# Layer 2 attention: probabilities turned by VectorE and transfers instead of TensorE

## The diff under test

Each head's 10 blocks are turned by one VectorE transpose that turns 32x32 squares, from SBUF to SBUF; 16 transfers per unit, each of 32 partitions with 2,560 contiguous bytes, then put the squares into their rows. SyncE issues 14 of them and ScalarE two; of the last unit each issues eight. The values product runs one unit later and in 20 products of 128 columns instead of 8 of 128 to 512. ScalarE copies the heads' result, output products add up over a sequence's 8 pairs in bank 6, and x is added to once per sequence. The reciprocals are taken in three parts; two of them stand between the two halves of the rotation. GpSimd rotates after its four normalizations.

```diff
-        FILLS = [[(0, 0, t) for t in range(4)], [(1, 0, t) for t in range(4)],
...
+        CHUNKS = 20
+        MOVES = [(i, j) for i in range(4) for j in range(4)]
+        ACT_MOVES = 2
...
-        v_tok = [tmp_sb(f"v_tok{i}", [128, TB, 128]) for i in range(3)]
+        v_tok = [tmp_sb(f"v_tok{i}", [128, TB, 128]) for i in range(4)]
         soft = [tmp_sb(f"soft{i}", [128, 2, 1280]) for i in range(2)]
-        softT = tmp_sb("softT", [128, len(FILLS) * 512])
+        turned = [tmp_sb(f"turned{i}", [128, 4, CHUNKS, 32]) for i in range(2)]
+        softT = [tmp_sb(f"softT{i}", [128, 4, CHUNKS, 32]) for i in range(2)]
...
-        def att_transpose(pe, u, f):
...
+        def att_values(pe, u):
+            pe.wait_ge(sem(f"chunks_moved{u % 2}"), 16 * len(MOVES) * (u // 2 + 1))
+            pe.wait_ge(sem("proj_read"), 3 * u + 3)
+            if u:
+                pe.wait_ge(sem("pv_read"), u)
+            for t in range(TB):
+                for jc in range(t + 1):
+                    for hd in range(2):
+                        lo, c = 64 * hd, 10 * hd + TILE_AT[t] // 128 + jc
+                        last = pe.matmul(bank[7][lo:lo + 64, 128 * t:128 * t + 128], v_tok[u % 4][:, jc, lo:lo + 64],
+                                         softT[u % 2][:, :, c, :], start=(jc == 0), stop=(jc == t))
+            last.then_inc(sem("pv_raw"), 1)
...
+            pe.matmul(bank[6][:, :], att_wo[:, p, :], head_out[u % 2][:, :], start=(p == 0), stop=(p == PAIRS - 1)) \
...
+            for s in range(-2, UNITS + 2):
+                if 0 <= s + 1 < UNITS:
+                    att_scores(pe, s + 1)
+                if s + 2 < UNITS:
+                    att_project(pe, s + 2, 2)
+                if 0 <= s - 2:
+                    att_output(pe, s - 2)
+                if s + 3 < UNITS:
+                    att_project(pe, s + 3, 0)
+                    att_project(pe, s + 3, 1)
...
+                if 0 <= s - 1 < UNITS:
+                    att_values(pe, s - 1)
...
+        def move(queue, u, i, j):
+
+            queue.dma_start(softT[u % 2][32 * j:32 * j + 32, i, :, :], turned[u % 2][32 * i:32 * i + 32, j, :, :]) \
+              .then_inc(sem(f"chunks_moved{u % 2}"), 16)
+
+        def att_sp(sp):
+            for u in range(UNITS):
+                sp.wait_ge(sem("p_turned"), 2 * u + 2)
+                if u >= 2:
+                    sp.wait_ge(sem("pv_raw"), B + u - 1)
+                for i, j in MOVES[ACT_MOVES:] if u + 1 < UNITS else MOVES[0::2]:
+                    move(nc.sync, u, i, j)
...
+            for s in range(-2, UNITS + 2):
+                score = 0 <= s + 1 < UNITS
+                if 0 <= s < UNITS:
+                    norm(s, 1, 3)
+                    norm(s, 1, 2)
+                if 0 <= s - 2:
+                    heads(s - 2)
                 if score:
-                    att_exp(act, u + 1, 3, 0)
-                if work:
-                    transposed(u, 0)
...
+                    att_exp(act, s + 1, 3, 0)
+                if s + 2 < UNITS:
+                    values(s + 2)
                 if score:
...
+                    att_exp(act, s + 1, 1, 0)
+                    att_exp(act, s + 1, 3, 1)
+                    att_exp(act, s + 1, 1, 1)
+                    norm(s + 1, 0, 3)
+                    att_exp(act, s + 1, 2, 0)
+                    att_exp(act, s + 1, 0, 0)
+                    norm(s + 1, 0, 2)
+                if 0 <= s < UNITS - 1:
+                    act.wait_ge(sem("p_turned"), 2 * s + 2)
+                    if s >= 2:
+                        act.wait_ge(sem("pv_raw"), B + s - 1)
+                    for i, j in MOVES[:ACT_MOVES]:
+                        move(nc.scalar, s, i, j)
                 if score:
...
+                    att_exp(act, s + 1, 2, 1)
+                    att_exp(act, s + 1, 0, 1)
...
+            def turn(u, hd):
+
+                dve.wait_ge(sem("p_normed_act"), 4 * u + 2 + 2 * hd)
+                dve.wait_ge(sem("p_normed"), 4 * u + 3 + hd)
...
+                nc.vector.transpose(turned[u % 2][:, :, 10 * hd:10 * hd + 10, :].rearrange("p j c b -> p c j b"),
+                                    soft[u % 2][:, hd, :].rearrange("p (c j a) -> p c j a", j=4, a=32)) \
+                  .then_inc(sem("p_turned"), 1)
...
+                if work:
+                    turn(s, 0)
+                    inverse(s, 2)
+                if score:
+                    for t, hd in MAX_ORDER[:4]:
+                        att_max(dve, s + 1, t, hd)
+                if work:
+                    turn(s, 1)
+                if 0 <= s - 2:
+                    add(s - 2)
+                if project:
+                    rope_cosine(dve, s + 3, 0)
+                if score:
+                    inverse(s + 1, 0)
+                if project:
+                    rope_swapped(dve, s + 3, 0)
+                if score:
+                    for t, hd in MAX_ORDER[4:]:
+                        att_max(dve, s + 1, t, hd)
+                if project:
+                    rope_cosine(dve, s + 3, 1)
+                if score:
+                    inverse(s + 1, 1)
+                if project:
+                    rope_swapped(dve, s + 3, 1)
```

More of the change, by code:

```diff
@@ L177, in x_written @@
             if k == 5:
-                return "pair_added", (PAIRS + 1) * (b + 1)
+                return "pair_added", 2 * (b + 1)
             if k == 7:
@@ L1140, in adaln_blocks @@
         TILES_RAW = {3: 1, 1: 2, 2: 2, 0: 2}
-        FILLS = [[(0, 0, t) for t in range(4)], [(1, 0, t) for t in range(4)],
-                 [(0, 1, 1), (0, 1, 2), (0, 1, 3), (0, 3, 3)], [(1, 1, 1), (1, 1, 2), (1, 1, 3), (1, 3, 3)],
-                 [(0, 2, 2), (0, 2, 3), (1, 2, 2), (1, 2, 3)]]
-        CHUNK_AT = {c: 128 * (4 * f + i) for f, fill in enumerate(FILLS) for i, c in enumerate(fill)}
+        CHUNKS = 20
+        MOVES = [(i, j) for i in range(4) for j in range(4)]
+        ACT_MOVES = 2
         q_rope = [tmp_sb(f"q_rope{i}", [128, T]) for i in range(2)]
@@ L1167, in stat_at @@
             return EXP_ORDER.index((t, hd))
-        def added(u):
-            return u + 1 + u // PAIRS + 1
         def att_project(pe, u, piece):
@@ L1239, in att_output @@
         def att_output(pe, u):
+            b, p = divmod(u, PAIRS)
             pe.wait_ge(sem("pv_read"), u + 1)
-            pe.matmul(bank[7][:, :], att_wo[:, u % PAIRS, :], head_out[u % 2][:, :], start=True, stop=True) \
+            if p == 0 and b:
+                pe.wait_ge(sem("pair_added"), 2 * b)
+            pe.matmul(bank[6][:, :], att_wo[:, p, :], head_out[u % 2][:, :], start=(p == 0), stop=(p == PAIRS - 1)) \
               .then_inc(sem("att_out"), 1)
@@ L1262, in att_pe @@
         def att_pe(pe):
[L1263 to L1266, removed]
-                if work:
[L1268 to L1271, removed]
+            for s in range(-2, UNITS + 2):
[8 more added lines that the diff above has]
+                    att_project(pe, s + 3, 1)
+                if s == UNITS - 1:
@@ L1272, in att_pe @@
                     pe.wait_ge(sem("s_exp"), 8 * UNITS)
                     ln_variance(pe, 5, 0)
-                if u == UNITS:
+                if s == UNITS:
+                    ln_variance(pe, 5, 1)
                     ln_centred(pe, 5, 2)
[L1276 to L1293, removed]
+                    ln_variance(pe, 5, 2)
+                if 0 <= s - 1 < UNITS:
+                    att_values(pe, s - 1)
@@ L1294, in att_pe @@
+                if s == UNITS - 2:
                     pe.wait_ge(sem("proj_read"), 3 * UNITS)
                     ln_centred(pe, 5, 0)
-                if u == UNITS - 1:
-                    ln_variance(pe, 5, 1)
-            ln_variance(pe, 5, 2)
+                if s == UNITS - 1:
+                    ln_centred(pe, 5, 1)
+        def move(queue, u, i, j):
+            queue.dma_start(softT[u % 2][32 * j:32 * j + 32, i, :, :], turned[u % 2][32 * i:32 * i + 32, j, :, :]) \
+              .then_inc(sem(f"chunks_moved{u % 2}"), 16)
@@ L1313, in att_act @@
         def att_act(act):
[L1315 to L1320, removed]
             def values(u):
                 act.wait_ge(sem("proj_raw"), 3 * u + 3)
-                if u >= 3:
-                    act.wait_ge(sem("pv_raw"), B + u - 2)
-                nc.scalar.activation(v_tok[u % 3][:, :, :], bank[0][:, :].rearrange("p (i c) -> p i c", i=TB),
+                if u >= 4:
+                    act.wait_ge(sem("pv_raw"), B + u - 3)
@@ L1327, in values @@
+                nc.scalar.activation(v_tok[u % 4][:, :, :], bank[0][:, :].rearrange("p (i c) -> p i c", i=TB),
                                      ACT.Copy).then_inc(sem("proj_read"), 1)
             def norm(u, hd, t):
-                act.wait_ge(sem("s_inv"), 2 * u + (1 if t in (1, 3) else 2))
+                act.wait_ge(sem("s_inv"), 3 * u + (1 if t == 3 else 2 + hd))
                 n = stat_at(t, hd)
                 p = soft[u % 2][:, hd, TILE_AT[t]:TILE_AT[t] + keys(t)]
```

(118 more changed lines are left out.)

## The program it belongs to

```python
q = split_heads(x @ Wq)
k = split_heads(x @ Wk)
v = split_heads(x @ Wv)
q = apply_rope(q)
k = apply_rope(k)
sim = jnp.einsum('bid,bjd->bij', q, k) * scale
sim = jnp.where(causal[None], sim, -jnp.inf)
attn = jax.nn.softmax(sim, axis=-1)
out = jnp.einsum('bij,bjd->bid', attn, v)
out = out.reshape(b, h, t, d).transpose(0, 2, 1, 3).reshape(b, t, h * d)
return out @ Wo + bo
```

## Where the time went without the edit

| what | before |
|---|---|
| time, median of 3 | 1319.96 us (1317.05 to 1320.26) |
| profiled execution: time, span | 1317.96 us, 1316.1 us |
| PE, DVE, ACT, POOL busy over the span | 86%, 65%, 67%, 50% |
| attention's exponentials, first to last start | 288.9 to 642.7 us |
| first maximum of a unit, then of the next | 568.40 and 579.55 us, 11.15 us apart |
| scores of the same unit begin | 566.79 us, 1.6 us ahead of its first maximum |
| last output of the attention ends | 658.8 us |

### Its profile

The page is one execution under the profiler, slowest core; times in us unless marked ns, Lnnn a source line. Parts: engine busy times, 40 slices in busy tenths (PEclk is TensorE's granted clock), DMA queues, the critical chain, the costliest instruction groups (busy, mean ns, idle before and its releaser), DMA issues.

```text
span 1316.1 us, 30612 instructions
## 1 busy us (share of the span) xinstructions
PE 1138.3 (86%) x11572; PEld 696.8 (53%) x11572; DVE 852.5 (65%) x2306; ACT 887.8 (67%) x2386; POOL 659.1 (50%) x678
## 2 busy tenths in 40 slices
PE   7884069579999999999879999996899888899988
PEld 5431069535555555555424666663566643566643
DVE  3558833367777777777463888884667735676744
ACT  3773013147887887878768788874898863888963
POOL 1012057447777777776240222223988811988820
PEclk8997559789999999999999899998999999999989
DMA  9002118410000000000030222210111100111100
GB/s 330 25 0 64 61 58 279 142 41 1 1 1 1 1 2 1 1 1 1 1 142 1 62 63 63 72 43 33 24 30 30 31 8 0 23 30 29 24 15 33
DMA packets 30336, 58.29 MB, mean 44 GB/s; under 512 B 5443, under 2 KB 17227, under 8 KB 29550
## 3 DMA queue, kind: packets, MB, share of 16 engines
q1 hardware_dynamic: 28142, 54.58, 13.3%
q0 software_dynamic: 2048, 1.74, 0.6%
HBM read 43.26 MB, written 6.55 MB: 38 GB/s over the span
## 4 chain that ended last, share of the span: by engine, by line
PE 62%; ACT 16%; DVE 11%; issue 6%; POOL 3%; DMA 2%; SPq 0%; ACTq 0%; DVEq 0%; POOLq 0%
ACT win_soft_local L1686 7%; PE bank L1234 5%; PE bank L1221 4%; PE pair L1180 4%; PE bank L1654 4%; PE bank L1635 4%; PE bank L1191 4%; PE bank L1674 3%; PE pair L1645 3%; PE bank L2454 2%; PE bank L1666 2%; PE pair L1183 2%; ACT win_sq_local L2235 2%; PE bank L2153 2%; PE pair L1191 2%
## 5 line engine op out<-in xcount | busy, mean ns | idle before, releaser
L1462 POOL TENSOR_TENSOR rope_part<-rope_part,rope_tab 128x512 f32<-128x512 f32 x64 | 81.7, 1276 | 91.1 <-DVE rope_part L1376 91.1
L2373 POOL TENSOR_TENSOR win_part<-win_part,scaled_tab 128x512 f32<-128x512 f32 x64 | 92.0, 1438 | 47.8 <-DVE win_part L2311 47.7
L1686 ACT ACTIVATE win_soft_local<-bank,win_neg_max_local,rq 128x128 f32<-128x128 f32 x256 | 114.2, 474 | 0.0
L1720 POOL TENSOR_TENSOR win_soft_alibi<-win_soft_alibi,win_inv_alibi 128x320 f32<-128x320 f32 x64 | 46.0, 721 | 135.2 <-DVE win_inv_alibi L1709 135.2
L1221 PEld LDWEIGHTS bank<-ident,soft 128*128 128x128 f32 x640 | 69.7, 141 | 80.0 <-ACT softT L1319 44.1
L1303 ACT ACTIVATE soft<-bank,neg_max 128x256 f32<-128x256 f32 (+3 forms) x224 | 111.0, 511 | 0.9 <-DVE neg_max L1382 0.9
L1221 PE MATMUL bank<-ident,soft 128*128 128x128 f32 x640 | 102.1, 282 | 7.5 <-ACT softT L1319 3.7
L278 POOL TENSOR_SCALAR h<-ln_norm,mod 128x512 f32<-128x512 f32 x28 | 24.3, 870 | 153.7 <-DVE ln_norm L262 153.7
L1474 POOL TENSOR_SCALAR soft<-soft,exp_inv 128x128 f32<-128x128 f32 (+1 forms) x128 | 95.8, 767 | 10.9 <-DVE exp_inv L1406 10.9
L1382 DVE CUSTOM_DVE_ANT_0 bank<-bank,att_mask 128x128 f32<-128x128 f32 (+3 forms) x224 | 98.3, 498 | 0.0
L1319 ACT ACTIVATE softT<-bank 128x512 f32<-128x512 f32 x128 | 77.7, 607 | 8.9 <-PE bank L1221 6.7
(11 more groups left out here) (408 smaller groups left out, 3249.7 us busy)
## 6 DMA issues: line engine op xcount, KB each, us to landing
moe_w<-in_moe_w SPq DMA_DIRECT2D x8, 960.0 KB, 6.1
y_tok<-in_moe_w SPq DMA_DIRECT2D x8, 960.0 KB, 6.6
sloped<-in_alibi_bias SPq DMA_DIRECT2D x22, 320.0 KB, 3.0
v_even<-v_odd SPq DMA_DIRECT2D x32, 128.0 KB, 2.2
moe_w<-in_alibi_bias SPq DMA_DIRECT2D x10, 320.0 KB, 2.9
v_even<-v_odd SPq DMA_DIRECT2D x32, 96.0 KB, 2.2
y_dram<-zeros SPq DMA_DIRECT2D x8, 256.0 KB
htok_dram<-htok SPq DMA_DIRECT2D x2, 1024.0 KB
```

The lines of the kernel that those rows point to most:

```text
L1462: nc.gpsimd.tensor_tensor(rope_part[2 * piece + 1][:, :], rope_part[2 * piece + 1][:, :], rope_tab[:, 2 * piece + 1, :], ALU.mult).then_in ...
L1686: nc.scalar.activation(a["soft"][u % 2][:, j, :], tile, ACT.Exp, bias=low, scale=rq[:, u % 2, j:j + 1], accum_out=a["sum"][:, u % 2, j:j + ...
L1720: nc.gpsimd.tensor_tensor(a["soft"][u % 2][:, js, :], a["soft"][u % 2][:, js, :], a["inv"][:, u % 2, js].unsqueeze(2).to_broadcast([128, 4 ...
L2373: nc.gpsimd.tensor_tensor(swapped, swapped, scaled_tab[:, 2 * j + 1, :], ALU.mult) \
```

## Expected

A loop of waits through four engines was to bound the kernel, at about 10.9 us per unit: some 0.25 us gained per unit, 8 us over 32 units, less about 2 us of drain, gives 1314 us, range 1286 to 1338.

## On the chip

Slower: a run takes 2.3% more time than it did.

The kernel became slower: 1347.68 us (median of 4, 1346.83 to 1351.41) against 1318.51 us for the kernel before (median of 4) on the same chip, a ratio of 1.0229 with a 95% interval of 1.020 to 1.0257. The profiled execution has a span of 1346.1 us, 30.0 us more than before.

The account below looks back on a forecast made before the run.

Parts of the forecast that it names:

- the likeliest case: Loop from unit to unit: about 10.9 us, if half of the two transfers' issuing hides under ScalarE's normalization; 1314 us.
- TensorE bounds the attention before and no longer after: Attention: TensorE busy 48.79 of 50 us before; without the 20 transposes it needs about 9 us per unit.
- my allowance of up to 1 us per unit: TensorE's values product: its shorter products give back up to 1 us of the 3.2 us saved per unit.
- VectorE at 9.5 to 10 us per unit, not the bound: VectorE per unit: loses copies and most adds, gains two transposes of 1.4 to 1.8 us each; weaker than the loop.
- A loop through several engines sets the pace: Unit to unit through four engines: first maximum to next first maximum, 11.3 us, or about 10.9 with half the issuing hidden.
- its first part: Loop, first maximum to second cosine's end: 7.5 us before, less copy and add (1.9), plus a transpose (1.4): 7.0 us.
- Its second part: Loop behind the second cosine: 0.1, normalization 0.6, two issues 0.9, last two exponentials 1.1, scores to next maximum 1.6 us.
- What the two issues cost in the loop: ScalarE's queue before the last exponentials: two issues of about 0.43 us each, half perhaps hidden under the normalization.
- SyncE's 14 issues: SyncE's queue per unit: 6.7 us of issuing plus a landing of 2 us or so fit into the unit of slack.
- The plain sum of 11.3 us: Loop from unit to unit with all terms in a row: 7.0 + 0.1 + 0.6 + 0.9 + 1.1 + 1.6 us.
- About 2 us for a longer drain, and nothing for the start: End of the kernel: a longer drain takes about 2 us off the gain; no term for the start.
- The strongest way to the other side: Loop: ScalarE pays both issues in full and transposes run at 1.8 us; loop 11.7 us, time about 1338 us.

## Afterwards

### Why the prediction was wrong: the transfers' issue was priced too low, and the likeliest case hid half of it

The main cause of the slowdown is that ScalarE issues two transfers per unit ahead of its last two exponentials, for which the next unit's scores wait. With these issues, and the waits that belong to them, put behind the exponentials, and nothing else changed, the usual distance (from one unit's first maximum to the next unit's) fell from 11.61 to 10.66 us and the kernel from 1347.7 to 1315.6 us; the kernel before took 1319.2 us beside it. With all 16 transfers issued by SyncE the distance was 10.66 us too, and the kernel took 1318.4 us.

- **TensorE bounds the attention before and no longer after: right.** It had 48.79 of 50 us busy before and 38.02 after, at a granted clock of 1.00 in both; in the unit from 575.62 to 587.23 us it was busy 8.80 us, where I had about 9. The values product in more, smaller pieces cost 78.6 us over all units against 76.0, so my allowance of up to 1 us per unit was too large. Two unused products put into TensorE's pause in each unit left the usual distance at 11.61 us and the time at 1348.7 us.
- **VectorE at 9.5 to 10 us per unit, not the bound: right.** In the same unit it was busy 9.45 of 11.61 us. A transpose of 1,280 elements took 1,508 ns; I had estimated 1.4 to 1.8 us, where the row that I scaled from gives 1.84 and no row gives 1.4. With half of one transpose per unit left out the kernel took 1345.9 us at a distance of 11.58 us, since VectorE then waited for TensorE's q projection instead. The Trainium skill, "VectorE: DVE Perf Modes", section "The three transpose paths", says that VectorE turns squares of 32x32 only; that is why the change needs its 16 transfers besides, and here the issuing of two of them, not the transposes, costs the pace. No run here turns larger squares on VectorE.
- **A loop through several engines sets the pace: right, but its first part runs elsewhere than I had it.** Its second part is as forecast: VectorE's second cosine product, the reciprocal, ScalarE's normalization, the issues, the last two exponentials, the scores. In the first part I had put VectorE's own work with a transpose. Measured, the first cosine product waits 0.24 us behind the transpose for TensorE's q projection, which waits for ScalarE's copy of v, and that for the v projection behind the scores. So halving the transpose gave back 0.03 us, not 0.7, and one of 1.8 us would have cost some 0.05 us by the same rows (an estimate), not the 0.4 that I counted. That 7.0 us for this part came near the measured time was in part luck.
- **What the two issues cost in the loop: this step failed.** I had 11.3 us for the loop with everything in a row and took 10.9 as the likeliest, on the assumption that half of 0.86 us of issuing hides under the normalization; no row stood behind that half. Measured in one turn: 7.20 us from the first maximum to the reciprocal, 0.08 us before the cosine product's end (predicted 7.0 to that end), 0.18 to the normalization (0.1), 1.47 from there to the first of the last two exponentials (0.64 + 0.86 = 1.5 in full, 1.07 in the likeliest case), 1.16 to the scores (1.1), 1.60 to the next maximum (1.6). The sum is 11.61. Nearly all of the normalization did overlap with the issuing, more than I had assumed, but the two issues took 1.35 us, not 0.86; that 1.5 in full is so close to 1.47 is two errors cancelling. I had priced the issues by a load from HBM on SyncE's queue at 0.43 us. These transfers inside SBUF took 0.59 us in the median on SyncE's queue and 0.61 on ScalarE's, and the trace of before already had transfers of this kind (v_even<-v_odd) at 0.46 and 0.60 us. The net cost of the issues was 0.95 us per unit, where the likeliest case had 0.43. SyncE's 14 issues were priced too low as well (6.7 us; at 0.59 each they are 8.3), but they still fit, as forecast: the values product waited 1.3 us for transfers in all.
- **The price of that step**: 11.61 instead of 10.9 us in the usual distance is 0.7 x 31 = 22 us of the 34 us between forecast and result. About 12 of the 22 are the stretch with the issues (1.47 instead of 1.07 us), the rest small amounts in the other terms. The plain sum of 11.3 us, put through the same working, gives about 1327 us: nearer, but still 21 us short.
- **About 2 us for a longer drain, and nothing for the start: too small.** In the profiled executions the unusually long distances grew by 9.1 us and the time behind the last unit's first maximum by 7.4 us. Part of the longer distances goes with the same cause: with the issues behind the exponentials the excess over 31 usual distances was 7.5 us instead of 11.3 (2.2 before the change). TensorE's granted clock was also lower in the first units, 0.79 to 0.85 from 290 to 330 us against 1.00 before, and how much that costs is not shown. The drain stayed 5.9 us longer than before with the issues moved, where ScalarE still issues eight transfers of the last unit (5.46 us in the lines below). It stayed as long with all 16 on SyncE's queue, so taking those eight away from ScalarE brought nothing. Two more differences are the following. The values run one unit later than before. And in parts of the drain TensorE works at half its clock: the granted clock was 0.69 over 680 to 690 us, 1.00 everywhere from 640 to 710 us before the change, and an output product of two records takes 2.07 us at 680.30, behind a wait of 3.16 us, but 1.02 us where the clock is full. Which of them costs how much was not tried.
- **The strongest way to the other side was nearly what happened.** I had named full payment of both issues together with transposes of 1.8 us, for a loop of 11.7 us and 1338 us. The issues did cost that much, the transposes did not, and the long first units and the drain took the time out of the range.

The drain of the kernel after, one line from ScalarE's queue, one from TensorE:

```profile
673.60 5.46 ACTq L1274 DMA_DIRECT2D softT<-turned  x8
...
680.30 2.07 PE L1225 MATMUL bank<-head_out,att_wo 128*128 128x512 f32 x2 [3.16 <-ACT head_out L1317]
```

With the issues out of the loop, the idea gains 0.49 us per unit (11.15 to 10.66), 15 us over 31 distances, and start, long units and drain take most of it back: in the profiled executions 1316.1 to 1311.0 us, and in the timed ones nothing that can be told from no change (0.9979, 0.9952 to 1.0006). Of the 3.2 us per unit that leave TensorE, the loop gives back only those 0.49. VectorE is then the busiest engine, 9.33 us in a unit of 10.66.

### What to carry to other kernels

A transfer issued from a computing engine's queue costs that queue as much as a small instruction, here 0.6 us each; look what stands behind it in program order, and put the issue behind the work that somebody waits for. Price an issue by a row of the same kind of transfer (SBUF to SBUF, same shape), not by the nearest load. When the busiest engine is relieved, write down the loop of waits from one unit to the next with all its latencies and take its full sum as the likeliest case: here the plain sum of 11.3 us was nearer to 11.61 than the hopeful 10.9, even though both rested on the same low price. An overlap that is counted on needs a row that shows it.

### What the runs showed of the hardware

The profile counts no issue of a transfer as busy time, yet ScalarE did not start the instruction behind two issues in program order until both had ended: the exponential at 584.47 us came 0.05 us after two issues that had taken 1.35 us. The other way round no row shows a cost: with the issues behind two exponentials in program order, the first one started at 568.39 us, before either exponential had started (568.84 and 569.40), so the queue runs ahead of the engine's arithmetic. The Trainium skill, "DMA: Bandwidth & Descriptors", section "Issuing engines are not separate DMA queues", says that starting transfers from several engines saves only the sequencer's time to start them, which is usually small beside the transfer. The first part agrees with these runs: with all 16 on SyncE's queue the usual distance was the same 10.66 us, and that queue was busy 10.0 us of it. "Usually small" did not hold here, with 0.59 us per issue against 2.1 us to landing, 16 times in each unit.

In two groups that were compared the transfers themselves disturbed nobody: with 119 GB/s moved instead of 1, VectorE's maxima of 512 elements took 0.70 us in both kernels, and the rotation's products on GpSimd 1,272 against 1,276 ns.
